# The attention terms of the edges move from a stage of their own into the dense stage of a graph kernel, with new orders on every engine

## The chip, the cores and the metric

One core of one Trainium2 chip runs the whole program in one launch. The metric is the device time of the execution in microseconds (us), the median of several runs. Engines are named as the profile names them: PE (TensorE), PEld (its weight loads), DVE (VectorE), ACT (ScalarE), POOL (GpSimd) and SP (SyncE, which only issues DMAs here). L1455 is line 1455 of the kernel below.

## What is computed

A graph of N = 50000 nodes with D = 256 features and E = 12500 edges, sorted by destination, goes through two residual blocks, both in float32: a two-layer graph attention network, and a message layer with a two-layer MLP. Cut to what matters here:

```python
def _gat_conv(x, edge_index, W, att_src, att_dst, bias, heads, out_ch, concat):
    loops = jnp.arange(n)
    src = jnp.concatenate([edge_index[0], loops])
    dst = jnp.concatenate([edge_index[1], loops])
    h = (x @ W).reshape(n, heads, out_ch)
    a_src = jnp.sum(h * att_src[None], axis=-1)
    a_dst = jnp.sum(h * att_dst[None], axis=-1)
    e = jax.nn.leaky_relu(a_src[src] + a_dst[dst], NEG_SLOPE)
    ...
    alpha = p / denom[dst]
    out = jax.ops.segment_sum(h[src] * alpha[..., None], dst, num_segments=n)
    ...
```

The first block is x = layernorm(x + g), where g comes from a layernorm of x, `_gat_conv` with 8 heads of 64, elu, and `_gat_conv` with one head of 256. The second adds the MLP of x plus the messages relu(x[src] + edge_attr) summed by destination, with two more norms.

Most nodes have no incoming edge, so their softmax is 1 for the edge to themselves. The kernel therefore computes every node as if it had none (the dense stage), and then mends the nodes that are a destination. The attention terms of the first layer (16 numbers, 8 heads for source and 8 for destination) are needed only for the two ends of each edge.

## The kernel before, in words

The stages run one after the other with a barrier between them: `prepare` (weights and index tables), `gat1_scores`, `gat1_softmax`, `dense`, `gat1_messages`, `gat2_scores`, `gat2_softmax`, `gat2_messages`, `gine`.

**`gat1_scores`** loops over T = 98 tiles of 128 edges. POOL gathers the rows of x of both ends with two indirect DMAs (L575), DVE takes their sums (L598), variance (L604) and normalises (L613), with the power -1/2 on POOL (L587); PE turns the rows (four transposes, L630) and multiplies them with the 16 attention columns `a1n` (eight matmuls of 16 columns, L641); ACT copies both results out of PSUM (L655, L661). SP stores the destination rows (`x_own_dram`, L670) and the turned rows (`ht_dram`, L677), which `gat1_messages` and `gat2_messages` read later. The terms stay in SBUF (`terms1`).

**`gat1_softmax`** adds the terms of the two ends (L786), takes the leaky relu (L790), has PE turn them from edges on partitions to tiles on partitions (L825), copies them out of PSUM (L794), and then runs eight segmented scans per pass (L728 and on), almost all on DVE.

**`dense`** loops over 98 groups of 512 nodes (four rows on each of 128 partitions; the last group has 84 partitions). For each group: load x (L1234), normalise it (`x_sums`, `rstd_of("x")`, `shift_of("x")`, `norm_x`), turn it (`turn_x`), split it into a high and a low part (`hi_of_x` on ACT, `lo_of_x` on DVE) and multiply by the first weights in three products (`gat1(m)`, m = 0 to 3); elu (`exp_of(m)` on ACT, `elu_of(m)` on DVE), its two parts (`elu_hi_of(m)` on ACT, `elu_lo_of(m)` on POOL, L1455), the second layer (`gat2(q)`), its copy to `h2_dram` (`copy_h2`, `store_h2`), the first residual and norm (`make_y`, `y_sums`, ..., `norm_y`, `store_x1`), the MLP (`turn_x1`, `mlp_hidden`, `hi_of_hidden`, `lo_of_hidden`, `mlp_out`), and the last two norms (`make_v`, `v_sums`, `rstd_of("v")`, `gain`, `add_beta`, `make_s`, `s_sums`, `rstd_of("s")`, `shift_of("s")`, `norm_s`, `store_out`). `rstd_of` is two POOL instructions (L1442, L1445).

The order of this stage's work is written out by hand: `each_group(engine, (lag, stage), ...)` lists, for one engine, what it issues in each of its steps. In step c the stage with lag l works on group c - l, and the engine issues them strictly in the order of the list, in a loop over four groups a turn between an unrolled head and tail. What has to wait for another engine waits on a semaphore, and everything behind it on the same engine waits too. SP's list is of the same kind: a DMA whose data are not ready holds up every later DMA of the queue. A step of one engine is no fixed span of time: the semaphores alone tie the engines' steps together.

Rings matter for this change. `xs` has four buffers, so that `load` of group c waits for both `y_set` of group c - 4:

```python
                if item.follows(4):
                    after(sp, y_set, item, -4)
```

`v` has two, so that `make_v` of a group waits for the output store of the group two before it:

```python
                    if item.follows(2):
                        dve.wait_ge(o_out.at(item - 2), o_out.count(item - 2, 16))
```

`h_bank` has two PSUM banks for the four products: `gat1(2)` waits for `elu_of(0)` of its group, `gat1(0)` for `elu_of(2)` of the group before. `make_s` (L1585) takes `v` and `x1b`, both in SBUF; `elu_lo_of` on POOL reads two tensors in SBUF as well.

## Time and profile before

| | us |
|---|---|
| three runs | 3789.22, 3789.25, 3792.5 |
| median | 3789.25 |
| the profiled execution | 3796.16 |
| its span | 3794.4 |
| share of the span: PE, PEld, DVE, ACT, POOL | 85%, 74%, 78%, 56%, 62% |

The span is that of the records inside the profiled execution, 1.8 us shorter than its time. Busy shares are averages over nine stages. A row of the timeline gives the start, the duration (of a run of equal instructions, from the start of the first to the end of the last), the engine, the line and operation, and in brackets the engine's idle time before it and what ended it. "x4" is four instructions. A row SPq is the issue of a DMA, not its transfer. A row of the windows gives, for a stretch of time, the busy time and number of instructions of each engine, then the granted clock of PE as a share of full speed, the busy share of the 16 DMA engines, and GB/s.

### The profile page before, as it was taken

Reading aid. Unit: us, or ns where it says so; the run is one execution under the profiler, and the core shown is the slowest. Engines: PE = TensorE matmul, PEld = TensorE weight load, DVE = VectorE, ACT = ScalarE, POOL = GpSimd, SP = SyncE. Lnnn points to the kernel's source line nnn. Section 1 sums busy time; section 2 is a strip of 40 time slices with the busy share of each in tenths; the row PEclk is TensorE's granted clock in tenths of the full one; section 3 lists DMA queues with packets and bytes.
Section 4 is the critical chain, followed back from the end, with each engine's and each line's share of the span. In section 5 each row is a group of like instructions: output and inputs, shape, how many; then the busy total and the mean of one; then the engine's idle time right before and its main releaser. Section 6 shows DMA issues by size and latency. Waiting matters only on the chain. (4 is left out here: it accounts for less than half of the span.)

```text
span 3794.4 us, 68429 instructions
## 1 busy us (share of the span) xinstructions
PE 3208.7 (85%) x18847; PEld 2804.3 (74%) x18847; DVE 2944.2 (78%) x6079; ACT 2133.3 (56%) x4318; POOL 2351.5 (62%) x2379
## 2 busy tenths in 40 slices
PE   0788389999999999999999999699999910666987
PEld 0677379889999899998899989688888800335775
DVE  3444668888888888888888888787877745885887
ACT  0122167777777777777777777455555500664554
POOL 0888146666666666666666666466666664676886
PEclk8555589999999999999999999899999955998999
DMA  1666122322223322233222232234444322674443
GB/s 53 199 208 208 59 75 104 111 109 106 101 104 111 111 105 105 99 111 111 106 108 100 106 111 103 85 102 115 117 119 120 115 87 64 212 225 126 149 151 101
DMA packets 277644, 446.84 MB, mean 118 GB/s; under 512 B 32986, under 2 KB 192749, under 8 KB 277562
## 3 DMA queue, kind: packets, MB, share of 16 engines
q1 hardware_dynamic: 244634, 363.56, 28.8%
q0 software_dynamic: 32928, 82.38, 7.0%
q8 instruction: 28, 0.46, 0.1%
q14 instruction: 54, 0.44, 0.0%
HBM read 196.98 MB, written 256.41 MB: 119 GB/s over the span
## 5 line engine op out<-in xcount | busy, mean ns | idle before, releaser
L1455 POOL TENSOR_TENSOR dense_elu_lo<-dense_elu,dense_elu_hi 128x512 fp32r<-128x512 f32 x392 | 517.4, 1331 | 395.3 <-ACT dense_elu_hi L1413 395.3
L1318 PE MATMUL bank<-w_part,dense_elu_lo 128*128 128x256 f32 x1568 | 441.6, 282 | 0.0
L1317 PE MATMUL bank<-w_part,dense_elu_hi 128*128 128x256 f32 x1568 | 441.3, 281 | 0.0
L1316 PE MATMUL bank<-w_part,dense_elu_hi 128*128 128x256 f32 x1568 | 441.2, 281 | 0.0
L1445 POOL TENSOR_TENSOR dense_ve_rstd_shift<-dense_ve_rstd_shift,minus_half 128x4 f32<-128x4 f32 x392 | 400.1, 1021 | 32.6
L1531 DVE SCALAR_TENSOR_TENSOR dense_elu<-dense_elu,bank 128x512 f32<-128x512 f32 x392 | 266.3, 679 | 138.7 <-ACT dense_elu L1402 138.7
L1284 PE MATMUL bank<-dense_xt_hi,w1n_part 128*128 128x512 f32 x784 | 321.0, 409 | 6.4 <-DVE dense_xt_lo L1511 4.5
L1285 PE MATMUL bank<-dense_xt_lo,w1n_part 128*128 128x512 f32 x784 | 310.5, 396 | 0.0
L1286 PE MATMUL bank<-dense_xt_hi,w1n_part 128*128 128x512 f32 x784 | 310.1, 395 | 0.0
L1413 ACT ACTIVATE dense_elu_hi<-dense_elu 128x512 fp32r<-128x512 f32 x392 | 245.8, 628 | 110.8 <-DVE dense_elu L1531 110.8
L1317 PEld LDWEIGHTS bank<-w_part,dense_elu_hi 128*128 128x128 f32 x1568 | 296.0, 189 | 8.8
L1318 PEld LDWEIGHTS bank<-w_part,dense_elu_lo 128*128 128x128 f32 x1568 | 297.2, 190 | 0.0
L1316 PEld LDWEIGHTS bank<-w_part,dense_elu_hi 128*128 128x128 f32 x1568 | 296.8, 189 | 0.0
L1442 POOL TENSOR_SCALAR dense_ve_rstd_shift<-dense_sums 128x4 f32<-128x4 f32 x392 | 77.9, 199 | 335.8 <-DVE dense_sums L1475 320.4
L1357 ACT ACTIVATE dense_h<-bank 128x512 f32<-128x512 f32 x196 | 116.3, 594 | 290.4 <-DVE dense_y L1545 290.4
L1402 ACT ACTIVATE dense_elu<-bank,minus_one 128x512 f32<-128x512 f32 x392 | 253.9, 672 | 11.0 <-PE bank L1286 10.9
L1475 DVE BATCH_NORM_STATS2 dense_sums<-dense_v 128x6 f32<-128x512 f32 x392 | 257.9, 700 | 0.3
L1318 PE MATMUL bank<-mw_part,dense_hid_lo 128*128 128x256 f32 x784 | 221.7, 283 | 0.0
L1316 PE MATMUL bank<-mw_part,dense_hid_hi 128*128 128x256 f32 x784 | 220.5, 281 | 0.0
L1317 PE MATMUL bank<-mw_part,dense_hid_hi 128*128 128x256 f32 x784 | 220.2, 281 | 0.0
L1464 POOL TENSOR_TENSOR dense_x1b<-dense_y,beta 128x1024 f32<-128x1024 f32 x98 | 216.2, 2206 | 0.0
L1383 ACT ACTIVATE dense_v<-dense_v,dense_ve_rstd_shift 128x256 f32<-128x256 f32 x392 | 202.9, 591 | 12.7 <-DVE dense_ve_rstd_shift L1482 12.7
(327 smaller groups left out, 10592.3 us busy)
## 6 DMA issues: line engine op xcount, KB each, us to landing
dense_x<-in_x SPq DMA_DIRECT2D x97, 512.0 KB, 4.1
h_dram<-dense_h SPq DMA_DIRECT2D x97, 512.0 KB, 2.9
x_dram<-dense_y SPq DMA_DIRECT2D x97, 512.0 KB, 3.2
out<-dense_v SPq DMA_DIRECT2D x97, 512.0 KB, 2.6
ht_dram<-gat_scores_ht SPq DMA_DIRECT2D x98, 256.0 KB, 2.3
gat_messages_ht<-ht_dram SPq DMA_DIRECT2D x98, 256.0 KB, 2.9
x_own_dram<-gat_scores_rows SPq DMA_DIRECT2D x98, 128.0 KB, 2.8
ends_dram<-gat_messages_ends SPq DMA_DIRECT2D x98, 128.0 KB, 1.7
```

The lines of the kernel that those rows point to most:

```text
L1284: pe.matmul(to, w[0][:, c, ch], chunk(hi[:, c, :, :]), start=(c == 0), stop=False)
L1285: pe.matmul(to, w[0][:, c, ch], chunk(lo[:, c, :, :]), start=False, stop=False)
L1286: last = pe.matmul(to, w[1][:, c, ch], chunk(hi[:, c, :, :]), start=False, stop=(c == KC - 1))
L1316: pe.matmul(part, hi[:, m, 2 * q + r, :], w[0][:, m, 0:D], start=False, stop=False)
L1317: pe.matmul(part, hi[:, m, 2 * q + r, :], w[1][:, m, 0:D], start=False, stop=False)
L1318: last = pe.matmul(part, lo[:, m, 2 * q + r, :], w[0][:, m, 0:D], start=False, stop=(r == 1 and m == chunks - 1))
L1402: act.activation(elu[item.slot(2)][:, m, :, 0:p], bank_cols(h_bank[m % 2], p), ACT.Exp, bias=k.minus_one[:, 0:1])\
L1413: act.activation(elu_hi[item.slot(2)][:, m, :, 0:p], elu[item.slot(2)][:, m, :, 0:p], ACT.Copy)\
L1445: pool.tensor_tensor(rstd[n][s][0:p, :], ve[n][s][0:p, :], k.half[0:p, :], ALU.pow)\
L1455: pool.tensor_tensor(elu_lo[s][:, m, :, 0:p], elu[s][:, m, :, 0:p], elu_hi[s][:, m, :, 0:p].bitcast(F32), ALU.subtract)\
L1475: last = dve.bn_stats(sums[n][s][0:p, q, :], two(t, q, p).rearrange("p r d -> p d r"))
L1531: dve.scalar_tensor_tensor(e, e, 1.0, bank_cols(h_bank[m % 2], p), ALU.min, ALU.max)\
```

## The change

`gat1_scores` is gone. Its work sits in `dense`: group c of nodes takes tile c of edges along (both are 98). The 16 terms now go through `terms_dram`, as 16 rows of 256 edge ends, and `gat1_softmax`, which now comes after `dense`, loads them with one DMA of 98 x 16 KB, so that its adds and leaky relu run on 98 partitions and the turning is not needed. Every engine's order is replaced, and POOL's is unrolled over all groups (the index of a gather is a fixed column). The diff, cut to its core:

```diff
-        with ExitStack() as inner:
-            k.terms1 = inner.enter_context(nc.sbuf_tensor("terms1", [P, T, 2, 2 * H], F32))
-            gat1_scores(nc, k, x)
-            gat1_softmax(nc, k)
         dense(nc, k, x, out)
+        k.p1 = sb("p1", [P, T, H])
+        k.ps1 = sb("ps1", [P, T, H])
+        gat1_softmax(nc, k)
         gat1_messages(nc, k)
...
+            dve.wait_ge(terms_in[0], 16)
             for j in range(2):
-                last = dve.tensor_tensor(raw[:, j, :, :], k.terms1[:, :, j, 0:H].rearrange("p t h -> p h t"),
-                                         k.terms1[:, :, 1, H:2 * H].rearrange("p t h -> p h t"), ALU.add)
+                last = dve.tensor_tensor(scores[:, j, :, :], terms[:, 0:H, j, :], terms[:, H:2 * H, 1, :], ALU.add)
             link(last)
...
+            sp.dma_start(terms[:, :, :, :].rearrange("t n j e -> t (n j e)"),
+                         k.terms_dram[:, :, :].rearrange("t n e -> t (n e)")).then_inc(terms_in[0], 16)
...
+        edge_ends = ring("edge_ends", 4, [P, 2, D + 1])
+        ends_t = ring("ends_t", 2, [P, 2, KC, P])
+        edge_terms = ring("edge_terms", 2, [2 * H, 2, P])
...
+            def store_own(item, p):
+                sp.wait_ge(ends_in.at(item), ends_in.count(item, 32))
+                sp.dma_start(k.x_own_dram[bass.ds(item.index(), 1), :, :].rearrange("t p d -> (t p) d"),
+                             edge_ends[item.slot(4)][:, 1, 0:D]).then_inc(own_out.at(item), 16)
+            def store_turned(item, p):
+                sp.wait_ge(ends_copied.at(item), ends_copied.count(item))
+                sp.dma_start(k.ht_dram[bass.ds(item.index(), 1), :, :].rearrange("t p n -> (t p) n"),
+                             ends_t[item.slot(2)][:, :, :, :].rearrange("p j c e -> p (j c e)"))\
+                    .then_inc(turned_out.at(item), 16)
+            def store_terms(item, p):
+                sp.wait_ge(terms_set.at(item), terms_set.count(item))
+                sp.dma_start(k.terms_dram[bass.ds(item.index(), 1), :, :].rearrange("t n e -> (t n) e"),
+                             edge_terms[item.slot(2)][:, :, :].rearrange("n j e -> n (j e)"))\
+                    .then_inc(terms_out.at(item), 16)
-            each_group(sp, (0, load), (4, store_x1), (7, store_out), (3, store_h2))
+            each_group(sp, (0, load), (1, store_own), (3, store_terms), (5, store_x1), (5, store_h2),
+                           (3, store_turned), (8, store_out))
...
             def mlp_hidden(m):
                 def stage(item, p):
                     after(pe, zt_lo_set, item, 0)
-                    after(pe, hid_lo_set[m:m + 1], item, -1)
+                    if m == 0:
+                        after(pe, terms_set, item, 3)
+                    if m == 1 or item.i is None:
+                        after(pe, hid_lo_set[m:m + 1], item, -1)
...
-            each_group(pe, (0, turn_x), (1, gat1(2)), (4, mlp_out(1)), (3, mlp_hidden(1)), (0, gat1(1)),
-                       (4, mlp_out(0)), (0, gat1(0)), (3, mlp_hidden(0)), (0, gat1(3)), (2, turn_x1), (1, gat2(1)),
-                       (1, gat2(0)))
+            def turn_ends(item, p):
+                pe.wait_ge(ends_normed.at(item), ends_normed.count(item))
+                after(pe, hid_lo_set[0], item, -4)
+                for j in range(2):
+                    for c in range(KC):
+                        last = pe.transpose(hid_bank[0][:, (j * KC + c) * P:(j * KC + c + 1) * P],
+                                            edge_ends[item.slot(4)][:, j, 1 + c * P:1 + (c + 1) * P], k.ident[:, :])
+            def terms_of_ends(item, p):
+                pe.wait_ge(ends_copied.at(item), ends_copied.count(item))
+                for c in range(KC):
+                    last = pe.matmul(hid_bank[0][0:2 * H, 0:2 * P], k.a1n[:, c, :], ends_t[item.slot(2)][:, :, c, :],
+                                     start=(c == 0), stop=(c == KC - 1))
+            each_group(pe, (4, mlp_hidden(1)), (1, gat1(1)), (1, terms_of_ends), (5, mlp_out(0)), (1, gat1(0)),
+                           (4, mlp_hidden(0)), (1, gat1(3)), (3, turn_x1), (2, gat2(1)), (1, gat1(2)), (2, gat2(0)),
+                           (0, turn_x), (0, turn_ends), (4, mlp_out(1)))
...
+            def norm_ends(item, p):
+                e = item.slot(4)
+                act.wait_ge(ends_shift_set.at(item), ends_shift_set.count(item))
+                act.wait_ge(own_out.at(item), own_out.count(item, 16))
+                for j in range(2):
+                    last = act.activation(edge_ends[e][:, j, 0:D], edge_ends[e][:, j, 0:D], ACT.Identity,
+                                          bias=ends_shift[e][:, j:j + 1], scale=ends_rstd[e][:, j:j + 1])
+                last.then_inc(ends_normed.at(item), 1)
+            def copy_ends(item, p):
+                act.wait_ge(ends_turned.at(item), ends_turned.count(item))
...
+                act.activation(ends_t[item.slot(2)][:, :, :, :].rearrange("p j c e -> p (j c e)"), hid_bank[0][:, :], ACT.Copy)\
+                    .then_inc(ends_copied.at(item), 1)
+            def copy_terms(item, p):
+                act.wait_ge(terms_ps.at(item), terms_ps.count(item))
...
+                act.activation(edge_terms[item.slot(2)][:, :, :].rearrange("n j e -> n (j e)"),
+                               hid_bank[0][0:2 * H, 0:2 * P], ACT.Copy).then_inc(terms_set.at(item), 1)
+            each_group(act, (1, copy_ends), (2, elu_hi_of(2)), (3, copy_h2(0)), (4, hi_of_hidden(1)), (1, exp_of(1)),
+                            (1, copy_terms), (3, norm_y), (6, norm_s), (0, norm_x), (1, exp_of(0)),
+                            (4, hi_of_hidden(0)), (1, exp_of(3)), (3, hi_of_x1(1)), (3, hi_of_x1(0)),
+                            (1, elu_hi_of(1)), (0, norm_ends), (1, elu_hi_of(3)), (2, copy_h2(1)), (1, exp_of(2)),
+                            (0, hi_of_x(1)), (0, hi_of_x(0)), (1, elu_hi_of(0)))
...
-            each_group(pool, (0, rstd_of("x")), (2, elu_lo_of(1)), (6, rstd_of("v")), (2, elu_lo_of(0)),
-                       (3, rstd_of("y")), (6, rstd_of("s")), (2, elu_lo_of(2)), (2, elu_lo_of(3)), (4, add_beta))
+            def gather_ends(item, p):
+                if item.follows(4):
+                    pool.wait_ge(own_out.at(item - 4), own_out.count(item - 4, 16))
+                    pool.wait_ge(ends_turned.at(item - 4), ends_turned.count(item - 4))
+                for j, idx in enumerate((k.src_idx, k.dst_idx)):
+                    pool.indirect_dma_start(
+                        out=edge_ends[item.slot(4)][:, j, 0:D], out_offset=None, in_=x[:, :],
...
+            def rstd_of_ends(item, p):
+                e = item.slot(4)
+                pool.wait_ge(ends_ve_set.at(item), ends_ve_set.count(item))
+                pool.tensor_tensor(ends_rstd[e][:, :], ends_ve[e][:, :], k.half[:, 0:2], ALU.pow)\
+                    .then_inc(ends_rstd_set.at(item), 1)
+            each_group_unrolled(pool, (5, elu_lo_of(0)), (7, add_beta), (2, rstd_of("x")), (2, rstd_of_ends),
+                                      (0, gather_ends), (8, rstd_of("v")), (4, elu_lo_of(1)), (4, elu_lo_of(3)),
+                                      (4, elu_lo_of(2)), (5, rstd_of("y")), (8, rstd_of("s")))
...
+            def ends_sums_of(item, p):
+                e = item.slot(4)
+                dve.wait_ge(ends_in.at(item), ends_in.count(item, 32))
+                dve.bn_stats(ends_sums[e][:, :], edge_ends[e][:, :, 0:D].rearrange("p j d -> p d j"))\
+                    .then_inc(ends_sums_set.at(item), 1)
...
+            def ends_variance(item, p):
...
+            def ends_shift_of(item, p):
...
-            each_group(dve, (5, lo_of_x1(1)), (4, make_y(1)), (7, make_s), (4, make_y(0)), (4, y_sums),
-                       (2, lo_of_x(1)), (2, lo_of_x(0)), (7, s_sums), (3, elu_of(2)), (4, shift_of("y")),
-                       (6, make_v(1)), (2, elu_of(1)), (5, lo_of_hidden(1)), (6, make_v(0)), (0, x_sums), (6, v_sums),
-                       (2, elu_of(0)), (7, shift_of("s")), (6, gain), (4, lo_of_x1(0)), (5, lo_of_hidden(0)),
-                       (2, elu_of(3)), (0, shift_of("x")))
+            each_group(dve, (5, lo_of_x1(0)), (3, elu_of(3)), (4, make_y(1)), (1, shift_of("x")), (7, make_s),
+                            (2, lo_of_x(1)), (2, lo_of_x(0)), (3, elu_of(2)), (4, make_y(0)), (4, y_sums),
+                            (1, ends_shift_of), (7, s_sums), (2, elu_of(1)), (4, shift_of("y")), (0, x_sums),
+                            (6, make_v(1)), (7, shift_of("s")), (6, make_v(0)), (5, lo_of_hidden(1)), (6, v_sums),
+                            (6, gain), (2, elu_of(0)), (0, ends_sums_of), (0, ends_variance), (5, lo_of_hidden(0)),
+                            (4, lo_of_x1(1)))
```

## Rows read from the trace of the kernel before

**Rows 1.** The head of the page: the span and the number of instructions.

```profile
span 3794.4 us, 68429 instructions
```

**Rows 2.** Windows: all of `gat1_scores`, and 80 steps of the dense stage.

```profile
88.74:413.91 325.17, 255.54 (x1176) 246.76 (x1176) 143.65 (x393) 68.67 (x197) 258.65 (x248) 0.50 0.64 198
707.40:2284.04 1576.64, 1575.16 (x10242) 1418.95 (x10241) 1395.96 (x2641) 1167.64 (x2241) 983.86 (x1040) 1.00 0.29 106
```

**Rows 3.** Timeline: the head of `gat1_softmax` up to its first scan.

```profile
413.91 2.88 DVE L786 TENSOR_TENSOR gat_softmax_raw<-terms 128x784 f32<-128x784 f32 x2 [10.21 <-PEq L225]
...
424.88 2.63 DVE L728 TENSOR_TENSOR_SCAN gat_softmax_run_max<-cut_first,gat_softmax_scores 98x128 f32<-98x128 f32 x8
```

**Rows 4.** Timeline, PE at full clock: transposes (dense), plain float32 matmuls of 256 columns (`gine`).

```profile
1194.66 1.03 PE L1263 MATMUL bank<-ident,dense_xn 128*128 128x128 f32 x8
...
3561.32 1.89 PE L2022 MATMUL bank<-gine_zt,mw 128*128 128x256 f32 x8
```

**Rows 5.** Timeline, DVE in the dense stage: neighbours in one step.

```profile
1173.88 0.68 DVE L1545 SCALAR_TENSOR_TENSOR dense_y<-bank,dense_x 128x512 f32<-128x512 f32 x1
1174.50 1.67 DVE L1585 SCALAR_TENSOR_TENSOR dense_v<-dense_v,dense_ve_rstd_shift,dense_x1b 128x256 f32<-128x256 f32 x4
1176.09 0.69 DVE L1545 SCALAR_TENSOR_TENSOR dense_y<-bank,dense_x 128x512 f32<-128x512 f32 x1
```

**Rows 6.** Timeline, SP in the dense stage: the store of h2 and the load behind it.

```profile
1200.00 0.33 SPq L1238 DMA_DIRECT2D h_dram<-dense_h  x1
...
1200.59 0.35 SPq L1234 DMA_DIRECT2D dense_x<-in_x  x1
```

**Rows 7.** DMA issues on the page: size, and median us from issue to landing.

```profile
dense_x<-in_x SPq DMA_DIRECT2D x97, 512.0 KB, 4.1
...
out<-dense_v SPq DMA_DIRECT2D x97, 512.0 KB, 2.6
```

**Rows 8.** Windows: one us in which four queued loads of x are under way.

```profile
482.00:483.00 1.00, 0.00 (x0) 0.00 (x0) 0.40 (x1) 0.00 (x0) 0.00 (x0) 0.50 1.01 397
```

**Rows 9.** Timeline, ACT in the dense stage, and the DVE instruction that waits for its exp.

```profile
1146.53 2.07 ACT L1383 ACTIVATE dense_xn<-dense_x,dense_ve_rstd_shift 128x256 f32<-128x256 f32 x4
1148.50 1.25 ACT L1402 ACTIVATE dense_elu<-bank,minus_one 128x512 f32<-128x512 f32 x2
...
1149.20 0.69 DVE L1531 SCALAR_TENSOR_TENSOR dense_elu<-dense_elu,bank 128x512 f32<-128x512 f32 x1 [0.75 <-ACT dense_elu L1402]
```

**Rows 10.** Timeline of `gat1_scores`: two gathers of POOL, and the sums of a tile.

```profile
96.50 1.01 POOL L575 DMA_INDIRECT gat_scores_rows<-in_x,dst_idx  x1 [0.30 <-issue]
96.93 0.70 DVE L598 BATCH_NORM_STATS2 gat_scores_sums<-gat_scores_rows 128x6 f32<-128x512 f32 x1 [1.95 <-DMA gat_scores_rows<-in_x,dst_idx]
...
97.82 1.02 POOL L575 DMA_INDIRECT gat_scores_rows<-in_x,src_idx  x1 [0.30 <-issue]
```

**Rows 11.** Groups by form: POOL's power on 128x2, in `gine`, 3500 to 3700 us.

```profile
L1961 POOL TENSOR_TENSOR gine_s_rstd<-gine_s_ve,minus_half 128x2 f32<-128x2 f32 x30 | 22.1, 737 | 0.7
```

**Rows 12.** Timeline, POOL in the dense stage: `rstd_of`, then two `elu_lo_of`.

```profile
1141.71 0.20 POOL L1442 TENSOR_SCALAR dense_ve_rstd_shift<-dense_sums 128x4 f32<-128x4 f32 x1 [1.65 <-DVE dense_sums L1475]
1141.99 1.06 POOL L1445 TENSOR_TENSOR dense_ve_rstd_shift<-dense_ve_rstd_shift,minus_half 128x4 f32<-128x4 f32 x1
1143.02 2.55 POOL L1455 TENSOR_TENSOR dense_elu_lo<-dense_elu,dense_elu_hi 128x512 fp32r<-128x512 f32 x2
```

**Rows 13.** Timeline, dense stage: a `make_s` of DVE during which POOL starts an `elu_lo_of`.

```profile
1154.70 2.72 DVE L1585 SCALAR_TENSOR_TENSOR dense_v<-dense_v,dense_ve_rstd_shift,dense_x1b 128x256 f32<-128x256 f32 x4
...
1155.84 1.29 POOL L1455 TENSOR_TENSOR dense_elu_lo<-dense_elu,dense_elu_hi 128x512 fp32r<-128x512 f32 x1 [1.25 <-ACT dense_elu_hi L1413]
```

**Rows 14.** Timeline of `gat1_messages`: DVE with two SBUF inputs beside two POOL instructions.

```profile
2553.54 0.99 POOL L1072 DMA_INDIRECT h_dram<-gat_messages_fix,last_idx  x1 [1.20 <-ACT gat_messages_fix L1043]
2553.99 2.44 DVE L1129 SCALAR_TENSOR_TENSOR gat_messages_y<-gat_messages_expd,gat_messages_y 128x512 f32<-128x512 f32 x1
2554.56 1.31 POOL L1059 TENSOR_TENSOR gat_messages_ht_lo<-gat_messages_ht,gat_messages_ht_hi 128x512 fp32r<-128x512 f32 x1
```

More of the change, by code:

```diff
@@ L767, in gat1_softmax @@
     with ctx:
-        link_sem, raw_set, raw_turned = sem("link"), sem("raw_set"), sem("raw_turned")
+        link_sem, terms_in = sem("link"), sem("terms_in")
         shifted, exps_set, shares_set, shares_turned, tables_set = (
             sem("shifted"), sem("exps_set"), sem("shares_set"), sem("shares_turned"), sem("tables_set"))
-        raw = sb("raw", [P, 2, H, T])
+        terms = sb("terms", [T, 2 * H, 2, P])
         scores = sb("scores", [T, 2, H, P])
@@ L818, in _ @@
             last.then_inc(tables_set[0], 1)
+        @block.sync
+        def _(sp):
+            sp.dma_start(terms[:, :, :, :].rearrange("t n j e -> t (n j e)"),
+                         k.terms_dram[:, :, :].rearrange("t n e -> t (n e)")).then_inc(terms_in[0], 16)
+            sp.wait_ge(terms_in[0], 16)
         @block.tensor
         def _(pe):
-            pe.wait_ge(raw_set[0], 1)
-            for j in range(2):
-                for h in range(H):
-                    last = pe.transpose(k.psum[2 * j + h // HB][0:T, h % HB * P:(h % HB + 1) * P], raw[:, j, h, :],
-                                        k.ident[:, :])
-            last.then_inc(raw_turned[0], 1)
             seg.turn(pe, 4, (False, True, False, True))
@@ L1143, in dense @@
 def dense(nc, k, x, out):
[L1147 removed]
+    N, D, HC, KC, MC, H, T = k.N, k.D, k.HC, k.KC, k.MC, k.H, k.T
     PER = 4
@@ L1153, in dense @@
     groups = full + 1
-    assert rest * R == N - full * G and 0 < rest < P
+    assert rest * R == N - full * G and 0 < rest < P and T == groups
     ctx, sb, sem = phase(nc, "dense")
@@ L1187, in dense @@
             {n: [rows_of[:, j, i, s, :] for s in range(2)] for i, n in enumerate("xyvs")} for j in range(3))
+        edge_ends = ring("edge_ends", 4, [P, 2, D + 1])
+        ends_t = ring("ends_t", 2, [P, 2, KC, P])
+        edge_terms = ring("edge_terms", 2, [2 * H, 2, P])
+        ends_sums, ends_ve, ends_rstd, ends_shift = (
+            ring(f"ends_{n}", 4, [P, w]) for n, w in (("sums", 6), ("ve", 2), ("rstd", 2), ("shift", 2)))
         gamma = k.gamma
@@ L1200, in each_group, with each_group_unrolled @@
             run(engine, groups + behind, PER, (behind + 2 * PER - 1) // PER * PER, (full - 1) // PER * PER, step)
+        def each_group_unrolled(engine, *stages):
+            for c in range(groups + max(lag for lag, _ in stages)):
+                for lag, stage in stages:
+                    if 0 <= c - lag < groups:
+                        stage(Item(None, c - lag, PER), rest if c - lag == full else P)
         def after(engine, sems, item, k):
@@ L1424, in hi_of_hidden @@
                 return stage
-            each_group(act, (3, norm_y), (0, norm_x), (1, exp_of(0)), (1, exp_of(3)), (4, hi_of_hidden(0)),
-                       (3, hi_of_x1(0)), (3, hi_of_x1(1)), (1, elu_hi_of(1)), (2, copy_h2(1)), (1, elu_hi_of(0)),
-                       (0, hi_of_x(1)), (6, norm_s), (0, hi_of_x(0)), (1, exp_of(2)), (2, copy_h2(0)),
-                       (1, elu_hi_of(3)), (1, elu_hi_of(2)), (0, exp_of(1)), (3, hi_of_hidden(1)))
+            def norm_ends(item, p):
[6 more added lines that the diff above has]
+                last.then_inc(ends_normed.at(item), 1)
@@ L1431, in _ @@
         @block.gpsimd
         def _(pool):
-            for t in [*xn, *y]:
+            for t in [*xn, *y, *edge_ends]:
                 last = pool.memset(t[:, :, D:D + 1], 1.0)
```

169 lines of the change are left out of this document (32 added, 137 removed).

## Prediction

> **What bounds the kernel now.** First the page, for the span [rows 1]; then windows laid on the stages [rows 2]; then timelines inside a step. Two stretches matter. `gat1_scores` takes 325.2 us, PE's clock at half. In the dense stage 80 steps take 1576.6 us, 19.7 each, and PE is busy for 1575.2 of them: PE bounds it. Its clock there is 1.00 of full. Per step DVE is busy 17.4, ACT 14.6, POOL 12.3 us [rows 2]. So work added there costs PE's time at least, and a new order may cost more if a chain of waits through several engines takes longer than PE's step.
>
> **The change, part by part** (per step, unless said).
> - Removed: `gat1_scores`, -325.2 us.
> - Softmax: its head took 11.0 us to the first scan [rows 3]. Now a DMA of 98 x 16 KB, 1.6 MB, takes some 4 to 5 us at the rates below and 1.2 to start, and adds and relu on 98x2048 instead of 128x1568 some 5 to 6: +1 us, ends -2 (the two adds as fast as the rest) and +6 (the DMA at half the rate).
> - PE: four transposes at 0.11 us and two plain float32 matmuls of 256 columns at 0.22 [rows 4]: +0.88, 86 us in all, and PE has no cover for them. The eight matmuls of 16 columns go with their stage.
> - DVE +1.0 (sums 0.7 [rows 10], two tiny ones), ACT +2.2 (two norms of 0.5 and a copy of 0.6, as [rows 9], and a smaller one), POOL +3.4 (two gathers at 1.32 start to start [rows 10], a power of 0.74 [rows 11]). All three stay under PE's 20.6 as sums; what counts is the order.
> - Fill and drain: one lag more, +5 (0 to 15).
>
> **The chain of waits in the new order.** I lay one step out from the start of `lo_of_x(0)` on DVE, t = 0.
> 1. `elu_of(2)`, `make_y(0)`: DVE instructions of this size start 0.6 apart and last 0.68 [rows 5]. y_set at 1.9.
> 2. Only now may SP issue `load` (the ring of four x). Behind it in the same SP step stand five stores and, last, `store_out` of group c-8. All their data have long been ready, so they leave as one burst: 2.51 MB. 106 GB/s at a share of 0.29 [rows 2] is 366 GB/s at full share, and four queued loads ran at 397 [rows 8]: 6.3 to 6.9, I take 6.5. Start-up 1.2 (the store's 2.6 [rows 7] less its 1.4 of transfer), 0.2 for SP to wake. Output store landed at 9.8. Were it not for bandwidth, seven issues some 0.55 apart (0.59 in [rows 6]) and the 2.6 would give 8.0.
> 3. `make_v(1)` of group c-6 waits for just this store (the ring of two v). It stands seven places behind `make_y(0)` on DVE and would be due near 7. Then `shift_of("s")`: 10.6.
> 4. ACT: `norm_s`, `norm_x`, each 1.97, `exp_of(0)`, and DVE's `elu_of(0)` 0.70 later [rows 9]: 15.3. `gat1(2)` on PE waits for it as well.
> 5. `elu_of(0)`, `ends_sums_of` 0.7, `ends_variance` 0.2: 16.8.
> 6. POOL: `rstd_of_ends` waits for that, 0.74, then the two gathers, 2.64, though nobody needs them for two steps, then `rstd_of("v")`, 1.35 [rows 10 to 12]: 21.6.
> 7. DVE's `make_s` waits for this. In the same moment POOL's next in line, `elu_lo_of(1)` and `(3)`, 2.5 together [rows 12], start, and `make_s` has two inputs in SBUF. In [rows 13] one such POOL instruction adds 1.05 to `make_s` (2.72 for 1.67 [rows 5]); in [rows 14] DVE starts 0.45 into a POOL instruction and ends only 0.56 after the second of two. I take both: 24.1.
> 8. `make_s` 1.6 [rows 5], `lo_of_x(1)` 0.6: next `lo_of_x(0)` at 26.2.
>
> The Trainium skill (SBUF — State Buffer, Who interferes with whom) says that a VectorE instruction with two SBUF inputs and a GpSimd instruction that reads SBUF exclude each other, the later one waiting for the whole of the first. The trace agrees with 1.05 and with 2.44 for 0.68 [rows 13, 14]. By that rule as by the rows it speaks against this place for `make_s`.
>
> PE needs 20.6, so this chain sets the step: 26.2 instead of 19.7. It is complete from step 8, the first with an output store, to step 97, 90 steps: +585. The other 8 cost PE's 0.88: +7.
>
> **Sum:** 3794.4 - 325.2 + 1 + 585 + 7 + 5 = 4068 of span, 4070 of the execution's own time. The profiled execution of before took 3796.2, 6.9 above the median shown, so against the medians 4063. With step 2 at 6.3 or 6.9 the step moves by -0.2 or +0.4, -18 or +36 us; with 8.0 instead of 9.8 landed it is 24.4, 3901.
>
> **The rivals.**
> - **Only one POOL instruction holds `make_s`:** DVE gets in after `elu_lo_of(1)`. 25.0 a step, 3950. For: in [rows 13] only one did. Against: [rows 14]. [...]
> - **None holds it:** POOL starts later than DVE. 23.7 a step, 3837. Against: [rows 12], where POOL's next starts as its power ends.
> - **The other side, the burst does not delay `make_v` and `make_s` is not held:** then DVE meets the load of x, 4.1 after its issue [rows 7] (`x_sums` at 6.2 instead of 5.0), and `make_v(1)` the store at 8.0, and the step is 24.4 less 2.5, 21.9: 198 us for 90 steps, 3675. It decides at 23.2 a step, where the 325 us are used up (312 over 90 steps). For: the transfers might overlap more than in one queue. Against: [rows 8] show that queue at its full rate already.
> - **The other side, PE stays the bound:** the steps drift so that no chain closes. 98 x 0.9 and 12: 3565. For: the sums per engine (DVE 18.4 of 20.6). Against: each link above stands in the code, from one step to the next, and drift cannot loosen a loop.
> - **The change doesn't do what it says:** the terms still come late, for example because the load of `terms_dram` is slow. Worth 5 us at most; no case of its own.
>
> **How the numbers follow.** Full chain 0.37 (its own range 3990 to 4110), one held 0.17, none held 0.20, load alone 0.09, PE-bound 0.14, anything else 0.03. The likeliest gives 4063. Less than 0.2%, 7.6 us, can't be told from no change. Faster: the two last named cases, a part of "none held" (its step may fall under 23.2) and of the rest, 0.27; within 0.2% 0.02; slower 0.71. The range leaves out the PE-bound case and the edges: 3630 to 4100.
>
> **What would show it.** Step, from the h2 stores: 26.2 if right, 20.6 if PE bounds. In the windows PE's busy share of the dense stage falls from 99.9% to some 79%, its clock near full. SP: seven DMAs in a burst once a step, then nothing; the output store lands 8 us after the load's issue, and DVE's `make_v(1)` idles for it. ACT's norms stand between `shift_of("s")` and `elu_of(0)`. `make_s` has a mean near 1.1 us an instruction instead of 0.55, its POOL neighbours 1.3. `rstd_of("v")` comes behind both gathers. Wrong if `make_v` never waits for a DMA, if gathers on POOL take much under 1.3, or if PE stays 99% busy; then the time is under 3700.

## The result and the profile after

| | before, us | after, us |
|---|---|---|
| median | 3790.88 (4 runs, 3789.22 to 3794.62) | 4140.07 (4 runs, 4136.54 to 4140.93) |
| profiled execution, its span | 3796.2, 3794.4 | 4136.5, 4134.8 |
| start to `dense` or `gat1_scores` | 88.7 | 88.3 |
| `gat1_scores` | 325.2 | none |
| `gat1_softmax` | 65.4 | 67.3 |
| `dense` | 1975.6 | 2651.1 |
| from `gat1_messages` on | 1339.5 | 1328.1 |
| one step of `dense` | 19.7 | 26.9 |

The ratio is 1.092 (95% interval 1.090 to 1.094). The forecast was 4063 us with a range up to 4100. Slower was right, and the mechanism is that of the likeliest case; the time lies 77 us above the forecast and outside the range. Windows of the kernel after, columns as in [rows 2]: `dense`, `gat1_softmax`, and the rest:

```profile
88.29:2739.39 2651.10, 2252.03 (x13328) 1869.15 (x13328) 1991.57 (x3528) 1636.86 (x3137) 1481.56 (x1578) 0.96 0.29 102
2739.39:2806.66 67.27, 5.81 (x28) 3.56 (x28) 48.77 (x105) 2.89 (x4) 0.00 (x0) 0.50 0.08 24
2806.66:4134.80 1328.14, 999.65 (x5067) 805.98 (x5067) 1007.74 (x2273) 629.90 (x1373) 887.90 (x833) 0.91 0.42 130
```

PE is busy for 85% of `dense`, no longer 99.9% as in [rows 2]: no engine bounds it. One step of SP's queue shows the burst:

```profile
1218.39 0.35 SPq L1093 DMA_DIRECT2D dense_x<-in_x  x1
1219.04 0.33 SPq L1109 DMA_DIRECT2D x_own_dram<-dense_edge_ends  x1
1219.55 0.33 SPq L1120 DMA_DIRECT2D terms_dram<-dense_edge_terms  x1
1220.09 0.56 SPq L1101 DMA_DIRECT2D x_dram<-dense_y  x1
1220.81 0.50 SPq L1097 DMA_DIRECT2D h_dram<-dense_h  x1
1221.51 0.55 SPq L1114 DMA_DIRECT2D ht_dram<-dense_ends_t  x1
1222.33 1.03 SPq L1105 DMA_DIRECT2D out<-dense_v  x1
1245.32 0.35 SPq L1093 DMA_DIRECT2D dense_x<-in_x  x1
```

Seven DMAs within 5 us, then nothing until the next load, 26.93 us after this one. And DVE in the same step (timeline, rows that matter):

```profile
1217.53 0.68 DVE L1489 SCALAR_TENSOR_TENSOR dense_y<-bank,dense_x 128x512 f32<-128x512 f32 x1
...
1222.88 0.69 DVE L1475 SCALAR_TENSOR_TENSOR dense_elu<-dense_elu,bank 128x512 f32<-128x512 f32 x1 [1.86 <-ACT dense_elu L1303]
...
1227.21 0.69 DVE L1509 SCALAR_TENSOR_TENSOR dense_v<-bank,dense_y 128x512 f32<-128x512 f32 x1 [2.17 <-DMA out<-dense_v]
1227.82 0.15 DVE L1426 SCALAR_TENSOR_TENSOR dense_ve_rstd_shift<-dense_sums,dense_ve_rstd_shift 128x4 f32<-128x4 f32 x1
...
1232.66 0.69 DVE L1475 SCALAR_TENSOR_TENSOR dense_elu<-dense_elu,bank 128x512 f32<-128x512 f32 x1 [0.54 <-ACT dense_elu L1303]
...
1234.00 0.17 DVE L1542 TENSOR_SCALAR dense_ends_ve<-dense_ends_sums 128x2 f32<-128x2 f32 x1
...
1239.07 3.66 DVE L1529 SCALAR_TENSOR_TENSOR dense_v<-dense_v,dense_ve_rstd_shift,dense_x1b 128x256 f32<-128x256 f32 x4 [1.80 <-issue]
1242.65 1.28 DVE L1455 TENSOR_TENSOR dense_xt_lo<-bank,dense_xt_hi 128x512 fp32r<-128x512 f32 x2
```

`make_v(1)` (L1509) idles 2.17 us for the output store; `make_s` (L1529) idles 1.80 us and then takes 3.66 for the 1.67 of [rows 5]. POOL shows what it waits for and what holds it:

```profile
1234.25 0.70 POOL L1407 TENSOR_TENSOR dense_ends_rstd<-dense_ends_ve,minus_half 128x2 f32<-128x2 f32 x1 [6.91 <-DVE dense_ends_ve L1542]
1235.12 1.14 POOL L1398 DMA_INDIRECT dense_edge_ends<-in_x,src_idx  x1 [0.17 <-issue]
1236.57 1.01 POOL L1398 DMA_INDIRECT dense_edge_ends<-in_x,dst_idx  x1 [0.31 <-issue]
1237.65 0.20 POOL L1368 TENSOR_SCALAR dense_ve_rstd_shift<-dense_sums 128x4 f32<-128x4 f32 x1
1237.93 1.04 POOL L1371 TENSOR_TENSOR dense_ve_rstd_shift<-dense_ve_rstd_shift,minus_half 128x4 f32<-128x4 f32 x1
1238.96 2.69 POOL L1381 TENSOR_TENSOR dense_elu_lo<-dense_elu,dense_elu_hi 128x512 fp32r<-128x512 f32 x2
```

POOL idles 6.91 us for `ends_variance`, with `rstd_of("v")` behind that wait and behind the gathers; `make_s` is stretched while the two `elu_lo_of` run. Over 78 steps (waits, 400 to 2500 us: us in total, times, longest) the DMA wait is there each time:

```profile
DVE dense_v L1509 <- DMA out<-dense_v: 169.9, 78, 2.9
```

### The profile page after: what moved, and what is told of

The parts are those of the page before. It is cut to its first block and busy times, and to the rows that moved or that the text cites. A ratio compares the mean times of both kernels' runs of the same rounds, so it can differ in the third digit from the quotient of the medians.

```text
span 4134.8 us, 67319 instructions
## 1 busy us (share of the span) xinstructions
PE 3264.6 (79%) x18439; PEld 2682.7 (65%) x18439; DVE 3082.4 (75%) x5977; ACT 2269.6 (55%) x4514; POOL 2372.4 (57%) x2429
## 5 line engine op out<-in xcount | busy, mean ns | idle before, releaser
L1164 PE MATMUL bank<-dense_xt_hi,w1n_part 128*128 128x512 f32 x784 | 338.9, 432 | 259.9 <-DVE dense_elu L1475 194.4
L1529 DVE SCALAR_TENSOR_TENSOR dense_v<-dense_v,dense_ve_rstd_shift,dense_x1b 128x256 f32<-128x256 f32 x392 | 346.4, 941 | 164.2 <-issue 164.0
L1199 PE MATMUL bank<-w_part,dense_elu_hi 128*128 128x256 f32 x1568 | 456.7, 291 | 0.0
L1200 PE MATMUL bank<-w_part,dense_elu_hi 128*128 128x256 f32 x1568 | 456.4, 291 | 0.0
L1407 POOL TENSOR_TENSOR dense_ends_rstd<-dense_ends_ve,minus_half 128x2 f32<-128x2 f32 x98 | 68.4, 698 | 640.5 <-DVE dense_ends_ve L1542 640.5
L1164 PEld LDWEIGHTS bank<-dense_xt_hi,w1n_part 128*128 128x128 f32 x784 | 151.7, 193 | 337.6 <-issue 233.7
L1166 PE MATMUL bank<-dense_xt_hi,w1n_part 128*128 128x512 f32 x784 | 327.2, 417 | 0.0
L1200 PEld LDWEIGHTS bank<-w_part,dense_elu_hi 128*128 128x128 f32 x1568 | 313.5, 200 | 11.4
L1199 PEld LDWEIGHTS bank<-w_part,dense_elu_hi 128*128 128x128 f32 x1568 | 315.7, 201 | 6.9
L1201 PEld LDWEIGHTS bank<-w_part,dense_elu_lo 128*128 128x128 f32 x1568 | 311.8, 199 | 0.0
L1509 DVE SCALAR_TENSOR_TENSOR dense_v<-bank,dense_y 128x512 f32<-128x512 f32 x196 | 133.2, 687 | 195.6 <-DMA out<-dense_v 193.8
L1323 ACT ACTIVATE dense_hid_hi<-bank 128x512 fp32r<-128x512 f32 x196 | 115.0, 587 | 282.6 <-PE bank L1201 282.6
L1194 PE MATMUL bank<-row_bias,ones 128*128 128x512 f32 x392 | 192.7, 492 | 82.1 <-DVE dense_v L1509 74.5
```

Source lines behind the costliest of these rows:

```text
L1164: pe.matmul(to, w[0][:, c, ch], chunk(hi[:, c, :, :]), start=(c == 0), stop=False)
L1166: last = pe.matmul(to, w[1][:, c, ch], chunk(hi[:, c, :, :]), start=False, stop=(c == KC - 1))
L1199: pe.matmul(part, hi[:, m, 2 * q + r, :], w[0][:, m, 0:D], start=False, stop=False)
L1200: pe.matmul(part, hi[:, m, 2 * q + r, :], w[1][:, m, 0:D], start=False, stop=False)
L1201: last = pe.matmul(part, lo[:, m, 2 * q + r, :], w[0][:, m, 0:D], start=False, stop=(r == 1 and m == chunks - 1))
L1529: last = dve.scalar_tensor_tensor(v[s][0:p, r, :], v[s][0:p, r, :], rstd["v"][s][0:p, r:r + 1], x1b[s][0:p, r, :], ALU.mult, ALU.add)
```

## The experiments

Every time below is a median; the kernel before is 3789.6 to 3794.4 us beside each, so a difference between two of them can be off by up to 5 us where they did not run side by side. Steps are means over the loads of x between about 600 and 2000 us: for the kernel after 53 steps from 600.29 to 2025.53, 26.89 us.

**store_ahead: is it the place of the output store?**

```diff
-            each_group(sp, (0, load), (1, store_own), (3, store_terms), (5, store_x1), (5, store_h2),
-                           (3, store_turned), (8, store_out))
+            each_group(sp, (8, store_out), (0, load), (1, store_own), (3, store_terms), (5, store_x1), (5, store_h2),
+                           (3, store_turned))
```

> The output store of group c-8 is issued ahead of the load in SP's step instead of behind it; nothing else. Theory (the chain through the burst): its data have been ready since the middle of the step before, so it has landed long before make_v(1), the 2.17 us for which make_v(1) waits go, and everything behind it moves forward by as much: a step of 24.7 us instead of 26.9, about -195 us, 3945 us. Rival 1 (the wait only moves): make_v(1) or elu_of(0) next waits for PE or ACT, and the step stays within 0.5 us of 26.9: over 4095 us. Rival 2 (the whole burst was bandwidth): the other stores still land late and hold norms or copies: a DMA wait of more than 1 us a step on ACT.

Measured 3959.9 us (1.0445, 1.0427 to 1.0462), -180; the step is 24.9. Between 400 and 2500 us no wait for a DMA is left on DVE or ACT, so both rivals fall. The wait of step 3 of the prediction cost about 2 us a step.

**rstd_ahead: what do `rstd_of_ends` and the gathers ahead of `rstd_of("v")` cost?**

```diff
-(2, rstd_of("x")), (2, rstd_of_ends), (0, gather_ends), (8, rstd_of("v")), (4, elu_lo_of(1)), (4, elu_lo_of(3)),
+(2, rstd_of("x")), (8, rstd_of("v")), (2, rstd_of_ends), (0, gather_ends), (4, elu_lo_of(1)), (4, elu_lo_of(3)),
```

> POOL makes rstd_of v ahead of rstd_of_ends and the two gathers instead of behind them; nothing else. Its input is ready by then, and POOL idles 6.9 us there. In the trace the wait of make_s (1.80 us) and its stretching (3.66 us for 1.67) then go, 3.8 us. Theory (a second chain runs beside it): elu_of(0) also releases gat1(2), gat2(0) and turn_x on PE and then hi_of_x on ACT, which ends only 1.4 us before lo_of_x(1) starts, so 1.4 us a step is all that can be won: 25.5 us, about -130 us, 4010 us. Rival (what I predicted, one chain only): 3.8 us or more a step, -340 us, 3800 us. Second rival: make_s now runs beside the gathers and is stretched by them as well: mean of an instruction over 0.7 us.

Measured 4048.5 us (1.068, 1.066 to 1.070), -92, a step of 25.8. The gain is near my theory's, and its reason is wrong: PE's chain does not bind. `make_s` is back at 1.66 us and no longer waits, but `shift_of("x")` right ahead of it, 0.15 us of work, now lasts 3.05. The hold has moved by one instruction: DVE waits for no data there, its instruction is only longer.

**both_ahead: do the two add up?** (Both edits.)

> Both edits at once. Theory: the two add up, -2.2 and -1.4, and since make_v no longer waits, PE has no gap of 2 us ahead of gat1(2), so its clock does not fall there and some 1.4 us of slow matmuls go too: a step of 21.9 to 23.3 us, 3680 to 3810 us. Rival 1: PE's 20.6 us of work bound the step at once, 3570 us. Rival 2: one of the two was the same wait seen twice, the gain is no larger than that of the larger one.

Measured 3869.7 us (1.021, 1.019 to 1.023), -270 for -180 and -92 alone: they add up, and nothing comes on top; the step is 23.9, just longer than expected. Its timeline shows the hold plainly, DVE first, then POOL:

```profile
1216.66 3.04 DVE L1426 SCALAR_TENSOR_TENSOR dense_ve_rstd_shift<-dense_sums,dense_ve_rstd_shift 128x4 f32<-128x4 f32 x1
1219.63 1.66 DVE L1529 SCALAR_TENSOR_TENSOR dense_v<-dense_v,dense_ve_rstd_shift,dense_x1b 128x256 f32<-128x256 f32 x4
```

```profile
1216.12 1.01 POOL L1398 DMA_INDIRECT dense_edge_ends<-in_x,dst_idx  x1 [0.30 <-issue]
1217.16 2.52 POOL L1381 TENSOR_TENSOR dense_elu_lo<-dense_elu,dense_elu_hi 128x512 fp32r<-128x512 f32 x2
```

A tile of 128x4 takes from 1216.66 to 1219.70, and POOL's second `elu_lo_of` ends at 1219.68. By the records `shift_of("x")` starts 0.5 us before the first `elu_lo_of`, and should have been done by then. Whether those 0.5 us belong to the gather can't be read from this.

**pair_apart: is it the two `elu_lo_of`, or the gathers?** (On both_ahead.)

```diff
-(2, rstd_of_ends), (0, gather_ends), (4, elu_lo_of(1)), (4, elu_lo_of(3)),
+(2, rstd_of_ends), (4, elu_lo_of(1)), (0, gather_ends), (4, elu_lo_of(3)),
```

> On top of both_ahead, POOL makes elu_lo_of(1) ahead of the two gathers and leaves elu_lo_of(3) behind them, so that the two no longer stand back to back. In both_ahead DVE's shift_of x, 0.15 us of work on two small tiles, lasts 3.03 us: it ends with the second of the two. Theory (a DVE instruction with two inputs in SBUF waits for POOL's tensor instructions, a gather does not hold it): shift_of x is back at 0.15 us, make_s runs beside the gathers at 0.42 us an instruction, and lo_of_x(1) starts when ACT's hi_of_x(1) is done, 2.0 us earlier: a step of 21.9 us, about -180 us against both_ahead, 3690 us, below the kernel before. Rival 1 (the gathers hold DVE too): shift_of x or make_s ends with the second gather, -0.8 us a step, 3800 us. Rival 2 (the long shift_of x is a slip of the record, nothing waits): no change, 3870 us.

Measured 3881.9 us (1.023, 1.021 to 1.025): 12 us slower than both_ahead, where I had expected 180 less. The mechanism that I expected for `shift_of("x")` and `make_s` is there, and none of its gain. DVE, then POOL:

```profile
1208.49 1.34 DVE L1426 SCALAR_TENSOR_TENSOR dense_ve_rstd_shift<-dense_sums,dense_ve_rstd_shift 128x4 f32<-128x4 f32 x1
...
1220.96 0.15 DVE L1426 SCALAR_TENSOR_TENSOR dense_ve_rstd_shift<-dense_sums,dense_ve_rstd_shift 128x4 f32<-128x4 f32 x1
1221.03 1.67 DVE L1529 SCALAR_TENSOR_TENSOR dense_v<-dense_v,dense_ve_rstd_shift,dense_x1b 128x256 f32<-128x256 f32 x4
```

```profile
1207.64 2.17 POOL L1390 TENSOR_TENSOR dense_x1b<-dense_y,beta 128x1024 f32<-128x1024 f32 x1
...
1220.53 1.14 POOL L1398 DMA_INDIRECT dense_edge_ends<-in_x,src_idx  x1 [0.15 <-issue]
1221.97 1.22 POOL L1398 DMA_INDIRECT dense_edge_ends<-in_x,dst_idx  x1 [0.30 <-issue]
```

`shift_of("x")` takes 0.15 us beside the first gather, and `make_s` 1.67 beside both: a gather holds neither. But `shift_of("y")`, at 1208.49, now meets `add_beta` and ends with it at 1209.8. It releases ACT's norms, and with them `exp_of(0)` and `elu_of(0)`. That this is why the step is as long as before is the next run's question.

**beta_pair: does the hold on `shift_of("y")` eat the gain?** (On pair_apart.)

```diff
-(5, elu_lo_of(0)), (7, add_beta), (2, rstd_of("x")), (8, rstd_of("v")),
+(5, elu_lo_of(0)), (2, rstd_of("x")), (7, add_beta), (8, rstd_of("v")),
```

> On top of pair_apart, POOL makes add_beta behind rstd_of x instead of ahead of it. In pair_apart DVE's shift_of y, two small tiles, lasts 1.34 us and ends with POOL's add_beta (2.17 us), and shift_of y releases ACT's norm_y, norm_s, norm_x and exp_of(0), and so elu_of(0) and the next step. Theory (the hold found in both_ahead has only moved from shift_of x to shift_of y): -1.2 us a step, about -110 us against pair_apart, 3770 us, and shift_of y is back near 0.15 us. Rival 1 (shift_of y is not on the path): no change, 3880 us. Rival 2 (the hold moves once more, to gain, which has two inputs in SBUF and starts some 2.5 us later): gain over 2.2 us instead of 1.67, and a part of the 110 us is lost.

Measured 3782.3 us (0.9982, 0.9973 to 0.9991), -100 against pair_apart. This kernel is as fast as the one before.

```profile
1207.74 0.15 DVE L1426 SCALAR_TENSOR_TENSOR dense_ve_rstd_shift<-dense_sums,dense_ve_rstd_shift 128x4 f32<-128x4 f32 x1
...
1212.27 2.04 DVE L1519 SCALAR_TENSOR_TENSOR dense_v<-dense_v,dense_sums,gamma 128x256 f32<-128x256 f32 x4
```

`shift_of("y")` is at 0.15. `gain` takes 2.04 us instead of 1.67 and pays a small part back: rival 2 in kind, short of the 2.2 that it named.

**exp_ahead and elu_ahead: the norms of ACT in the chain.** (exp_ahead on pair_apart, elu_ahead on exp_ahead.)

```diff
-(1, copy_terms), (3, norm_y), (6, norm_s), (0, norm_x), (1, exp_of(0)),
+(1, copy_terms), (1, exp_of(0)), (3, norm_y), (6, norm_s), (0, norm_x),
```

> On top of pair_apart, ACT makes exp_of(0) ahead of its norms of y, s and x instead of behind them. Theory: elu_of(0) then has its input when DVE comes to it, DVE's wait of 0.55 us goes, and PE's wait for elu_of(0) falls from 1.3 to 0.7 us: -0.55 us a step at most, about -50 us against pair_apart. Rival 1: norm_y comes 0.6 us later and make_y or turn_x1 waits for it: no gain. Rival 2: PE's own work is the bound already in pair_apart: no gain, PE's waits under 0.3 us a step in both.

```diff
-(7, shift_of("s")), (6, make_v(0)), (5, lo_of_hidden(1)), (6, v_sums), (6, gain), (2, elu_of(0)),
+(7, shift_of("s")), (2, elu_of(0)), (6, make_v(0)), (5, lo_of_hidden(1)), (6, v_sums), (6, gain),
```

> On top of exp_ahead, DVE makes elu_of(0) ahead of make_v(0), lo_of_hidden(1), v_sums and gain instead of behind them, some 4 us earlier. Theory: PE's wait for elu_of(0) goes altogether, and PE's own work is the bound: from the starts in the trace of both_ahead it is the 19.7 us of before, 0.35 for the four transposes and 0.96 for the two float32 matmuls, each of which the records show as two: 21.0 us a step, total near 3610 us. Rival: DVE, busy 21.2 of 23.9 us in both_ahead, is the bound with its own work and its waits for ACT: step over 22 us, over 3700 us.

Measured 3819.6 us (1.006, 1.005 to 1.008), -62, and 3759.9 us (0.991, 0.989 to 0.992), another -60. Both gains are real, the second far smaller than forecast: at 22.6 us a step PE was not yet the bound, since `shift_of("y")` was still held (1.23 us) and PE waited 0.6 us for the norm behind it.

**beta_elu: all six edits.** (add_beta as in beta_pair, on elu_ahead, which has its own edit and those of store_ahead, rstd_ahead, pair_apart and exp_ahead.)

> The same edit on top of elu_ahead, the fastest so far. Theory: shift_of y lasts 1.23 us there and releases norm_y, which PE's turn_x1 waits for (1.1 us a step), so -1.1 us a step: 21.5 us, about -100 us, 3660 us, PE then waits under 0.5 us a step. Rival 1 (PE's own 21.0 us and the weight loads bound it earlier): 3700 us or more. Rival 2 (add_beta now delays rstd_of v and the hold falls on gain or make_s): no gain, 3760 us.

Measured 3676.2 us (0.970, 0.969 to 0.972), -84 against elu_ahead: 3% faster than the kernel before, and 464 us faster than the changed kernel, with all the work of the ends. In a window of `dense` PE is busy for 98.9%:

```profile
700.00:2100.00 1400.00, 1384.28 (x8754) 1182.70 (x8754) 1157.86 (x2316) 1070.51 (x2063) 994.79 (x1029) 1.00 0.37 128
```

So PE bounds it, at 21.7 us a step. My sum of PE's starts was 21.0. Some 0.25 of the other 0.7 is a wait of PE for ACT's `copy_terms` in each step; where the rest lies is open.

**store_second: place in the burst, or the burst as a whole?**

```diff
-            each_group(sp, (0, load), (1, store_own), (3, store_terms), (5, store_x1), (5, store_h2),
-                           (3, store_turned), (8, store_out))
+            each_group(sp, (0, load), (8, store_out), (1, store_own), (3, store_terms), (5, store_x1), (5, store_h2),
+                           (3, store_turned))
```

> The changed kernel with the output store issued directly behind the load, in the same burst, instead of as its last member; the bytes and the moment of the burst are as they were. Theory (the transfers of one queue are served in order, the burst is 2.51 MB long): load and store together are 1.05 MB, landed some 4.6 us after the load's issue, while make_v(1) is due 6.7 us after it; its wait goes as in store_ahead: 3960 us. What comes behind it in the burst lands 1 us later than it did and nobody waits for that. Rival (the transfers of a burst share the rings and end together): the store still lands 7 to 8.7 us after the load's issue, make_v(1) waits 1 us or more, over 4030 us.

Measured 3962.5 us (1.0456, 1.044 to 1.047), the same as store_ahead. The store's own median from issue to landing is 4.7 us here, as in the kernel after; it is only issued 0.6 us after the load instead of 3.9. That puts it at 5.3 us after the load's issue, near the theory's 4.6 and not the rival's 7 to 8.7; whether one queue serves its transfers in order, this run does not settle. Of the seven DMAs only the place of this one mattered, as `make_v(1)` waits for it and nobody waits for the other stores.

**order_alone: the order or the added work?** The kernel before with its `gat1_scores`, and in `dense` only the lags and the order of the changed kernel (every list without the stages of the ends).

```diff
-            each_group(sp, (0, load), (4, store_x1), (7, store_out), (3, store_h2))
+            each_group(sp, (0, load), (5, store_x1), (5, store_h2), (8, store_out))
...
-            each_group(pool, (0, rstd_of("x")), (2, elu_lo_of(1)), (6, rstd_of("v")), (2, elu_lo_of(0)),
-                       (3, rstd_of("y")), (6, rstd_of("s")), (2, elu_lo_of(2)), (2, elu_lo_of(3)), (4, add_beta))
+            each_group(pool, (3, elu_lo_of(0)), (5, add_beta), (0, rstd_of("x")), (6, rstd_of("v")),
+                       (2, elu_lo_of(1)), (2, elu_lo_of(3)), (2, elu_lo_of(2)), (3, rstd_of("y")), (6, rstd_of("s")))
```

> The kernel before, its gat1_scores kept, with only the order and the lags of the dense stage taken from the changed kernel: no gathers, no work of the edges' ends in the dense stage. Theory (the order is the cost): the chain of waits is the same, less three DMA issues in the burst (1.6 us), and less POOL's gathers, after which PE's chain holds it 1.4 us lower: a step of 23.9 us for 19.7, about +380 us, 4170 us, slower than the changed kernel itself, and make_v(1) waits for the output store in every step. Rival (the added work is the cost): the order alone costs under 0.3 us a step, 3790 to 3820 us.

Measured 4181.5 us (1.103, 1.101 to 1.105), +391 from the order alone. Its DVE timeline:

```profile
1228.70 0.69 DVE L1566 SCALAR_TENSOR_TENSOR dense_v<-bank,dense_y 128x512 f32<-128x512 f32 x1 [0.92 <-DMA out<-dense_v]
...
1238.15 2.70 DVE L1586 SCALAR_TENSOR_TENSOR dense_v<-dense_v,dense_ve_rstd_shift,dense_x1b 128x256 f32<-128x256 f32 x4
1242.79 1.29 DVE L1512 TENSOR_TENSOR dense_xt_lo<-bank,dense_xt_hi 128x512 fp32r<-128x512 f32 x2 [1.94 <-ACT dense_xt_hi L1366]
```

The wait for the store is there without any ends, the hold on `make_s` is 1.0 us, and here PE's chain (`elu_of(0)`, `gat1(2)`, `gat2(0)`, `turn_x`) does end last, 1.94 us after DVE is free.

**order_mended: the same order with four of the edits.**

```diff
-            each_group(sp, (0, load), (5, store_x1), (5, store_h2), (8, store_out))
+            each_group(sp, (8, store_out), (0, load), (5, store_x1), (5, store_h2))
...
-(3, norm_y), (6, norm_s), (0, norm_x), (1, exp_of(0)),
+(1, exp_of(0)), (3, norm_y), (6, norm_s), (0, norm_x),
...
-(3, elu_lo_of(0)), (5, add_beta), (0, rstd_of("x")), (6, rstd_of("v")),
+(3, elu_lo_of(0)), (0, rstd_of("x")), (5, add_beta), (6, rstd_of("v")),
...
-(7, shift_of("s")), (6, make_v(0)), (5, lo_of_hidden(1)), (6, v_sums), (6, gain), (2, elu_of(0)),
+(7, shift_of("s")), (2, elu_of(0)), (6, make_v(0)), (5, lo_of_hidden(1)), (6, v_sums), (6, gain),
```

> order_alone (the kernel before with gat1_scores, the dense stage in the new order without the work on the ends) with four of the edits of beta_elu: the output store ahead of the load, exp_of(0) ahead of the norms, elu_of(0) ahead of make_v(0), add_beta behind rstd_of x. Theory (the order is slow because of these places and PE is the bound without them): PE's starts in beta_elu, 21.8 us a step, less 0.96 for the two matmuls of the ends and 0.35 for their transposes give 20.5 or less, so 19.7 to 20.5 us a step, 3790 to 3870 us, and the added work costs 1.3 to 2.1 us a step in all: the time is beta_elu's 3676 plus 325 for gat1_scores less 130 to 210. Rival (the new order has further links that bind, whatever is mended): over 22 us a step, over 4015 us; the work on the ends would then have been nearly free.

Measured 3897.0 us (1.028, 1.026 to 1.030), 27 above the upper end I gave, a step of 20.7. Two holds are still in it: `shift_of("y")` (1.04 us) beside `elu_lo_of(0)`, and `make_s` (2.69 us) beside the second of the pair `elu_lo_of(1)` and `(3)`, which nothing parts here. It gives back 285 of the 391 us. beta_elu needs 3676 + 325 - 3897 = 104 us more than this kernel without its `gat1_scores`, about 1.1 us a step; as beta_elu has one edit more (gathers part the pair), this is a lower estimate of what the ends' work costs in a good order. It is about a third of the 325 us that `gat1_scores` took.

## Why the prediction was right, and where it was not

The mechanism stands: a chain through SP's burst, `make_v(1)`, ACT's norms, `ends_variance`, POOL's gathers, `rstd_of("v")` and `make_s` set the step, and taking the wait for the store or the place of `rstd_of("v")` out of it shortened the step each time. Its signs are there: the burst of seven, PE at 85% of `dense` (for some 79), its clock near full at 0.96, a mean of 0.97 us for an instruction of `make_s` (for 1.1). What failed is the sum, first of all the transfer in step 2. Its terms, from the start of `lo_of_x(0)` (1216.3) in the step shown:

| step of the prediction | forecast | measured |
|---|---|---|
| 1 y_set | 1.9 | 1.9 |
| 2 output store landed | 9.8 | 10.9 |
| 3 end of `shift_of("s")` | 10.6 | 11.6 |
| 4 start of `elu_of(0)` | 15.3 | 16.3 |
| 5 end of `ends_variance` | 16.8 | 17.8 |
| 6 end of `rstd_of("v")` | 21.6 | 22.6 |
| 7, 8 end of `make_s` | 25.7 | 26.4 |
| next `lo_of_x(0)` | 26.2 | 26.9 |

- **Step 2 was sized too small, 1.1 us: this is the step that failed.** I took 6.5 us for the transfer of 2.51 MB, from rates of large, equal transfers [rows 2, 8], and 1.2 to start. The packets of the burst lie between 1.0 and 8.4 us after the load's issue, so the transfer took 7.4; start and landing together took 1.4. From the load's issue to the landing it was 8.8 us, not 7.7. The rate that I used (386 GB/s) is reached only in the second part; in the first, SP is still issuing (last column). The 0.2 for SP to wake was 0.18.

```profile
1219.00:1222.00 3.00, 3.00 (x20) 2.32 (x19) 2.02 (x4) 0.33 (x1) 2.67 (x5) 1.00 0.83 259
1222.00:1226.00 4.00, 3.80 (x17) 2.73 (x16) 2.16 (x4) 3.17 (x7) 3.95 (x3) 1.00 1.04 396
```

- **Step 3 left out a wait.** I had `make_v(1)` due near 7. DVE comes to it at 8.7, as `elu_of(1)` idles 1.86 us for ACT's exp. The store hides this wait: without the store's, DVE can start `make_v(1)` 2.2 us earlier and not 4, and my case of a store landed at 8.0 would by the same sum have given 25.1 a step and not 24.4.
- **Steps 4 to 6 were right:** each ends 1.0 us late, which is the delay of step 2 handed on.
- **Steps 7 and 8, -0.3 us:** the hold is 2.0, not 2.5, and `make_s` starts 0.1 us after the power and needs 1.67 for my 1.6. My two cases "one instruction holds" and "none holds" fall. I took the size from [rows 14], where the first of the two POOL instructions is an indirect DMA; in pair_apart the two gathers, indirect DMAs as well, hold nobody, so what held DVE in that row from its start is open.
- Together 0.7 us a step, 62 us over 90 steps. **The term for fill, drain and the other 8 steps** (12 us) was too small by 16. The loads of groups 6 to 8 are already 25.0 and 24.8 us apart, before any output store can be waited for, where I had put 20.6: 9 us of the 16. They are as long as a step of store_ahead (24.9), which has no wait for the store either, so the chain sets the step even without that wait. The rest I did not trace.

```profile
173.71 0.34 SPq L1093 DMA_DIRECT2D dense_x<-in_x  x1
198.72 0.34 SPq L1093 DMA_DIRECT2D dense_x<-in_x  x1
223.52 0.34 SPq L1093 DMA_DIRECT2D dense_x<-in_x  x1
```

- Softmax cost +1.9 for +1: its load took 8.2 us from issue to first use, for the 5 to 6 that I had, and adds and relu 4.7. The stages from `gat1_messages` on came 11 us shorter, which I had not forecast. In the traces of the other eleven kernels, whose edits do not touch these stages, they take 1328 to 1338 us, so most of the 11 need not come from the change; its cause is open.
- Of span these are the whole miss: 62 + 16 + 1 - 11 make 68, and 4135 was measured for 4068. The other 10 us between the medians are the profiled executions: that of before lay 6.9 us above the median shown, that of after lies 3.6 below its own.
- **The range** ended at 4100, since I took the bounds of step 2 alone (+36 us). A chain of some ten terms, repeated 90 times, deserved more: 0.7 us a step was enough to leave it. The likeliest case had a range of its own up to 4110, and 4140 lies outside that as well.
- **PE +0.88 was wrong as well**, off the path here: the two float32 matmuls take 0.96 us a step, not 0.44. The trace has two records for each, so the eight records of [rows 4] were four matmuls. With the transposes it is 1.3 us a step.
- **The hold was right in size and too narrow in kind.** I tied it to `make_s`. The runs show it on whichever of `shift_of`, `gain` and `make_s` stands beside POOL's tensor instructions on DVE. So "take `rstd_of("v")` ahead" brought 92 us and not the 340 that the chain as I wrote it promises: the links are not those of one instruction.

## What to carry to other kernels

When a queue issues a burst, ask which of its transfers somebody waits for, and issue that one first: one word moved in a list was worth 180 us here. Place POOL's tensor instructions beside DVE work that reads PSUM or only one SBUF tile, and look for small DVE instructions with a long duration, as they hold up whole chains: 0.15 us of work lasted 3.05. And judge such an edit by the timeline, not by the time alone, since pair_apart freed both instructions that it aimed at and gained nothing until the next hold was gone.
